# Late weights behind the first tile's probability writes, experts behind the readback of its band

## What was changed

Of SyncE's transfers, the second half of tile 0's probabilities and both reads of its band now come before any W1 section, and a wait for the second read (`band_loaded[1]`) is put ahead of the first sections; the sections then go in three groups of two. GpSimd does its copies first, then sends the first part of the late weights (Wo of layer 0 and the router) and the first row once the probabilities of tile 0 are written, and its two W1 sections once both halves of the band are read back. GpSimd's waits for `rel_loaded` go. The step lists of TensorE, VectorE and ScalarE are new. TensorE's list gets `heat 7`, a single 128x256 product of ones into a free bank. The diff is cut: of the step lists, only the first lines of TensorE's.

```diff
--- before.py
+++ after.py
@@ -53,7 +53,7 @@
 CENTRED_AT = 26
 FREE_BANK = 2
 WIDE = (BIT_EPS / 127.0) ** 2
-PARTS_LOADED = (2, 3, 3, 4, 6, 8)
+PARTS_LOADED = (2, 4, 6, 8)
 EXPERTS_BY_POOL = PARTS_LOADED[0]
 WAIT_FOR_QUERIES = 1
...
-    scores 0, keys0 1, scores 2, values0 0, probs_T 0, scores 4, probs_T 1, probs_T 2, scores 6, keys1 0, scores 8, values1 0, probs_T 3, scores 10,
-    weigh 0, inverse 0, probs_T 4, probs_T 5, probs_T 6, probs_T 7, scores 13, weigh 1, inverse 1, probs_T 8, band_T 0, probs_T 9, probs_T 10, rel_v 0,
-    probs_T 11, out0 0, inverse 2, weigh 2, probs_T 12, probs_T 13, ffn_in 0, router 0, probs_T 14, probs_T 15, experts 0, weigh 3, inverse 3, up 0,
...
+    scores 0, keys0 1, scores 2, values0 0, scores 4, probs_T 0, probs_T 1, scores 6, keys1 0, scores 8, values1 0, probs_T 2, probs_T 3, scores 10,
+    inverse 0, probs_T 4, heat 7, probs_T 5, probs_T 6, weigh 0, probs_T 7, scores 13, band_T 0, inverse 1, probs_T 8, weigh 1, probs_T 9, probs_T 10,
+    rel_v 0, probs_T 11, out0 0, weigh 2, inverse 2, probs_T 12, probs_T 13, ffn_in 0, router 0, probs_T 14, probs_T 15, experts 0, weigh 3, inverse 3,
...
-SIDE_BY_SIDE = {0: 2, 2: 2, 4: 2, 6: 2, 8: 2, 10: 3, 13: 3, 16: 3, 19: 3, 22: 2, 24: 2, 26: 3, 29: 3}
+SIDE_BY_SIDE = {0: 2, 2: 2, 4: 2, 6: 2, 8: 2, 10: 3, 13: 3, 16: 3, 19: 3, 22: 2, 24: 1, 25: 2, 27: 2, 29: 3}
...
@@ -450,28 +450,27 @@
                 for section in range(PARTS_LOADED[slot], PARTS_LOADED[slot + 1]):
                     load_expert(sp, section % E, section // E)
             write_probs(0)
+            write_probs(1)
+            read_band(0)
+            read_band(1)
             for half in range(2):
                 sp.wait_ge(k0_ready[half], 1)
             sp.wait_ge(q0_ready, 2)
             sp.wait_ge(pool_consts, 2)
+            sp.wait_ge(band_loaded[1], 16)
             load_experts(0)
-            write_probs(1)
-            read_band(0)
-            load_experts(1)
-            read_band(1)
             for m in range(T):
                 sp.dma_start(mask_u8[:, m, :], tile(mask, m)).then_inc(mask_loaded, 16)
-            load_experts(2)
-            write_probs(2)
             sp.wait_ge(b1_zeroed, 1)
             for i in range(PARTS):
                 sp.wait_ge(b1_split, 2 * i + 1)
                 sp.dma_start(b1_parts[ROWS * i:ROWS * i + E, :], b1_cut[:, i, :]).then_inc(b1_ready, 16)
+            write_probs(2)
+            load_experts(1)
             read_band(2)
-            load_experts(3)
             write_probs(3)
             read_band(3)
-            load_experts(4)
+            load_experts(2)
             sp.dma_start(rows[:, 1:, :].rearrange("p r d -> p (r d)"), rows_in[D:].partition_broadcast(P)).then_inc(rows_loaded[1], 16)
             sp.wait_ge(v0_psum, 1)
             sp.wait_ge(k1_psum, 1)
@@ -521,12 +520,6 @@
                              setup("of_head_v").unsqueeze(1).unsqueeze(3).broadcast_to([P, 3, H8, DK]), ALU.mult).then_inc(pool_consts, 1)
             Gp.tensor_tensor(mxv[:, :, :].rearrange("p g (h d) -> p g h d", h=H8), setup("mxv_plus").rearrange("p (g d) -> p g d", g=G).unsqueeze(2).broadcast_to([P, G, H8, DK]),
                              setup("of_head_x").rearrange("p (g h) -> p g h", g=G).unsqueeze(3).broadcast_to([P, G, H8, DK]), ALU.mult).then_inc(pool_consts, 1)
-            for loaded in rel_loaded:
-                pool.wait_ge(loaded, 16 * RG)
-            for e in range(EXPERTS_BY_POOL):
-                load_expert(pool, e, 0)
-            pool.dma_start(late_mem[:, 0:LATE_FIRST], late[:, 0:LATE_FIRST]).then_inc(late_loaded[0], 16)
-            pool.dma_start(rows[:, 0, :], rows_in[0:D].partition_broadcast(P)).then_inc(rows_loaded[0], 16)
             Gp.tensor_copy(v0[:, :, :, DK:ROWS], step_v.unsqueeze(2).broadcast_to([P, T, H, STEPS])).then_inc(steps_ready, 1)
             Gp.memset(b1_parts[:, :], 0.0).then_inc(b1_zeroed, 1)
             Gp.memset(oh[:, :], 0.0).then_inc(oh_zeroed, 1)
@@ -538,6 +531,14 @@
                     pool.wait_ge(b1_split, 2 * i + 1)
                     Gp.tensor_tensor(b1_sb[:, :], b1_sb[:, :], b1_cut[:, i, :], ALU.subtract).then_inc(b1_split, 1)
                     pool.wait_ge(b1_split, 2 * i + 2)
+            for written in w_written[:C]:
+                pool.wait_ge(written, 16 * RG)
+            pool.dma_start(late_mem[:, 0:LATE_FIRST], late[:, 0:LATE_FIRST]).then_inc(late_loaded[0], 16)
+            pool.dma_start(rows[:, 0, :], rows_in[0:D].partition_broadcast(P)).then_inc(rows_loaded[0], 16)
+            for loaded in band_loaded[:C]:
+                pool.wait_ge(loaded, 16)
+            for e in range(EXPERTS_BY_POOL):
+                load_expert(pool, e, 0)
             pool.wait_ge(mask_loaded, 16 * T)
             Gp.tensor_scalar(mask_add[:, :, :], mask_u8[:, :, :], MASKED, None, ALU.mult).then_inc(pool_order, 1)
             pool.wait_ge(pool_order, 1)
```

More of the change, by code:

```diff
@@ L119 @@
 PE_ORDER = steps("""
-    scores 0, keys0 1, scores 2, values0 0, probs_T 0, scores 4, probs_T 1, probs_T 2, scores 6, keys1 0, scores 8, values1 0, probs_T 3, scores 10,
-    weigh 0, inverse 0, probs_T 4, probs_T 5, probs_T 6, probs_T 7, scores 13, weigh 1, inverse 1, probs_T 8, band_T 0, probs_T 9, probs_T 10, rel_v 0,
-    probs_T 11, out0 0, inverse 2, weigh 2, probs_T 12, probs_T 13, ffn_in 0, router 0, probs_T 14, probs_T 15, experts 0, weigh 3, inverse 3, up 0,
-    band_T 1, up 1, rel_v 1, up 2, up 3, out0 1, up 4, up 5, ffn_in 1, up 6, up 7, router 1, down 0, experts 1, down 1, up 8, up 9, up 10, l1_in 0,
@@ new lines @@
+    inverse 0, probs_T 4, heat 7, probs_T 5, probs_T 6, weigh 0, probs_T 7, scores 13, band_T 0, inverse 1, probs_T 8, weigh 1, probs_T 9, probs_T 10,
+    rel_v 0, probs_T 11, out0 0, weigh 2, inverse 2, probs_T 12, probs_T 13, ffn_in 0, router 0, probs_T 14, probs_T 15, experts 0, weigh 3, inverse 3,
+    up 0, band_T 1, up 1, up 2, rel_v 1, up 3, out0 1, up 4, up 5, ffn_in 1, up 6, up 7, router 1, down 0, experts 1, down 1, up 8, up 9, up 10, l1_in 0,
+    up 11, l1_q 0, up 12, scores 16, up 13, up 14, up 15, probs_T 16, scores 19, down 2, down 3, probs_T 17, probs_T 18, probs_T 19, inverse 4,
@@ L128 @@
+    scores 22, weigh 4, probs_T 20, l1_in 1, l1_q 1, probs_T 21, probs_T 22, scores 24, scores 25, probs_T 23, scores 27, inverse 5, probs_T 24, weigh 5,
+    scores 29, probs_T 25, probs_T 26, probs_T 27, out1 0, inverse 6, probs_T 28, weigh 6, probs_T 29, probs_T 30, probs_T 31, inverse 7, weigh 7,
+    out1 1, bit_T 0, bit 0, bit_T 1, bit 1
 """)
 DVE_ORDER = steps("""
-    scores 0, keys0 1, scores 1, scores 2, scores 3, probs_T 0, scores 4, scores 5, scores 6, scores 7, values0 0, probs_T 2, scores 8, scores 9,
@@ L131 @@
[L131 to L134, removed]
@@ L135 @@
-    scores 25, probs_T 23, inverse 5, scores 26, scores 27, scores 28, probs_T 24, unload 5, probs_T 25, probs_T 26, scores 29, scores 30, sums 6,
-    scores 31, inverse 6, probs_T 28, probs_T 29, out1 0, sums 7, unload 6, x3_stats 0, inverse 7, unload 7, quantise 0, out1 1, x3_stats 1, bit_T 0,
-    quantise 1, bit_T 1, finish 0, finish 1
+    scores 0, scores 1, keys0 1, scores 2, scores 3, scores 4, scores 5, scores 6, scores 7, probs_T 0, values0 0, scores 8, scores 9, sums 0, probs_T 2,
+    probs_T 3, inverse 0, scores 10, scores 11, scores 12, unload 0, band_T 0, sums 1, probs_T 6, inverse 1, scores 13, unload 1, scores 14, scores 15,
@@ new lines @@
+    sums 2, rel_v 0, probs_T 11, out0 0, ffn_stats 0, inverse 2, unload 2, ffn_in 0, sums 3, router 0, experts 0, band_T 1, inverse 3, unload 3, rel_v 1,
+    out0 1, ffn_stats 1, ffn_in 1, router 1, experts 1, ffn_out 0, l1_stats 0, l1_in 0, l1_q 0, scores 16, scores 17, scores 18, scores 19, scores 20,
+    scores 21, sums 4, ffn_out 1, l1_stats 1, l1_in 1, inverse 4, scores 22, scores 23, l1_q 1, sums 5, scores 24, scores 25, probs_T 23, unload 4,
+    inverse 5, scores 26, scores 27, scores 28, unload 5, probs_T 24, probs_T 25, scores 29, probs_T 26, scores 30, sums 6, scores 31, inverse 6,
@@ L138 @@
+    probs_T 28, out1 0, unload 6, probs_T 29, sums 7, x3_stats 0, inverse 7, unload 7, quantise 0, out1 1, x3_stats 1, bit_T 0, quantise 1, bit_T 1,
+    finish 0, finish 1
 """)
 ACT_ORDER = steps("""
-    scores 0, scores 1, scores 2, scores 3, probs_T 1, scores 4, scores 5, scores 6, scores 7, scores 8, scores 9, keys1 0, scores 10, probs_T 4,
-    probs_T 5, values1 0, probs_T 7, scores 11, scores 12, probs_T 8, band_T 0, probs_T 9, probs_T 10, scores 13, scores 14, scores 15, probs_T 12,
-    ffn_in 0, probs_T 13, probs_T 14, probs_T 15, band_T 1, gelu 0, ffn_in 1, gelu 1, l1_in 0, scores 16, gelu 2, gelu 3, scores 17, scores 18,
@@ L143 @@
-    scores 19, probs_T 16, probs_T 17, probs_T 18, probs_T 19, scores 20, scores 21, l1_in 1, scores 22, probs_T 20, scores 23, probs_T 21, probs_T 22,
+    scores 0, scores 1, scores 2, scores 3, scores 4, scores 5, scores 6, scores 7, probs_T 1, keys1 0, scores 8, scores 9, values1 0, probs_T 4,
```

(3 more changed lines are left out.)

## What the kernel has to compute

```python
x = x + L0_xattn(layernorm(x), ctx, ctx)      # with relative positions
x = x + L0_ffn(layernorm(x))                  # 4 experts, top 1, then a layer norm
x = x + L1_xattn(layernorm(x), ctx, ctx, mask)  # causal
x = x + L1_ffn(layernorm(x))                  # 8-bit activations, ternary weights

# L0_xattn
rel_k = rel_k_table[ids]; rel_v = rel_v_table[ids]   # ids = clip(k - q, -16, 16) + 16
logits = einsum('bhqd,bhkd->bhqk', q, k) + einsum('bhqd,qkd->bhqk', q, rel_k)
w = softmax(logits)
x = einsum('bhqk,bhkd->bhqd', w, v) + einsum('bhqk,qkd->bhqd', w, rel_v)
return x @ Wo.T + bo

# L0_ffn
expert_idx = argmax(x @ W_router)
h = gelu(einsum('th,ehi->tei', x, W1) + b1)          # W1: 4 x 256 x 1024
y = einsum('te,tei->ti', onehot(expert_idx), h) @ Wo + bo + x
return layer_norm(y, ln_gamma, ln_beta)
```

## The kernel as it stood

| what | value |
| --- | --- |
| measured, median of 3 runs | 135.16 us (134.9 to 135.49) |
| the profiled execution: time, span of its slowest core | 134.96 us, 133.2 us |
| spans of cores 0 to 7 | 132.7, 129.1, 132.8, 129.1, 131.4, 133.2, 131.6, 127.5 us |
| mean granted TensorE clock, cores 0 to 7 | 0.983, 0.988, 0.960, 0.988, 0.970, 0.970, 0.972, 0.989 |
| TensorE busy | 118.1 us (89%), 1010 matmuls |
| VectorE, ScalarE, GpSimd busy | 76.8, 67.6, 34.0 us |
| memory read and written | 11.24 MB, 2.87 MB: 106 GB/s over the span |

### Its profile

One profiled execution on the slowest core, in us unless ns is written; L12 is line 12 of the kernel. 1 busy time (PEld: TensorE's weight loads), 2 busy tenths in 40 slices (PEclk: granted clock), 3 DMA queues, 4 the chain that ended last, 5 costly groups with the idle time before them and its releaser, 6 DMA issues. The chain is left out here.

```text
span 133.2 us, 2904 instructions; the slowest of 8 cores (127.5 to 133.2 us)
## 1 busy us (share of the span) xinstructions
PE 118.1 (89%) x1010; PEld 99.8 (75%) x1010; DVE 76.8 (58%) x314; ACT 67.6 (51%) x199; POOL 34.0 (26%) x57
## 2 busy tenths in 40 slices
PE   7979999998891998975999999999999998989841
PEld 7968777777671986865999998999898766757520
DVE  5837379999933947422004224713820777979972
ACT  4047147999791792503301110022176997999650
POOL 8779600019400821000041000270000023042320
PEclk9999999999999599999999999999999999999985
DMA  4894575656994848638993000000000000000002
GB/s 116 176 320 145 132 138 203 155 148 145 246 353 96 250 89 149 242 82 194 335 341 135 0 5 2 0 2 0 5 0 0 0 5 0 2 2 5 0 0 79
DMA packets 8954, 14.31 MB, mean 107 GB/s; under 512 B 1804, under 2 KB 5132, under 8 KB 8940
## 3 DMA queue, kind: packets, MB, share of 16 engines
q1 hardware_dynamic: 8188, 12.23, 33.4%
q0 software_dynamic: 416, 1.45, 4.0%
q10 hardware_dynamic: 336, 0.45, 1.2%
HBM read 11.24 MB, written 2.87 MB: 106 GB/s over the span
## 5 line engine op out<-in xcount | busy, mean ns | idle before, releaser
L645 ACT ACTIVATE rel<-sm,mx 128x256 f32<-128x256 f32 (+1 forms) x48 | 24.4, 547 | 6.2 <-DVE mx L795 6.1
L795 DVE CUSTOM_DVE_ANT_0 sm<-PS,rel 128x256 f32<-128x256 f32 x32 | 18.0, 630 | 0.0
L494 POOL TENSOR_TENSOR rs<-rs,minus_half 128x1 f32<-128x1 f32 x10 | 5.9, 587 | 41.0 <-DVE rs L720 40.8
L947 PE MATMUL PS<-w,w_mem 128*128 128x128 f32 x128 | 15.7, 278 | 0.0
L947 PE MATMUL PS<-rel,w_mem 128*128 128x128 f32 x128 | 15.6, 278 | 0.0
L947 PEld LDWEIGHTS PS<-w,w_mem 128*128 128x128 f32 x128 | 14.9, 192 | 0.2
L947 PEld LDWEIGHTS PS<-rel,w_mem 128*128 128x128 f32 x128 | 14.9, 192 | 0.1
L1078 PE MATMUL PS<-const_mem,rel 128*128 128x128 f32 x80 | 13.5, 296 | 1.2 <-ACT rel L645 0.7
L795 DVE CUSTOM_DVE_ANT_0 sm<-PS,mask_add 128x256 f32<-128x256 f32 (+1 forms) x32 | 9.6, 352 | 6.8 <-issue 6.8
L588 ACT ACTIVATE wt<-PS 128x512 f32<-128x512 f32 (+1 forms) x21 | 11.3, 558 | 4.1 <-PE PS L1078 3.8
L1078 PEld LDWEIGHTS PS<-const_mem,rel 128*128 128x128 f32 x80 | 10.0, 166 | 3.8 <-issue 2.0
(11 more groups left out here) (175 smaller groups left out, 217.9 us busy)
## 6 DMA issues: line engine op xcount, KB each, us to landing
w_mem<-in_w SPq DMA_DIRECT2D x6, 512.0 KB, 6.6
w_mem<-in_w POOLq DMA_DIRECT2D x2, 512.0 KB, 8.4
wf_mem<-in_wf SPq DMA_DIRECT2D x1, 1024.0 KB, 11.4
band<-w_scr SPq DMA_DIRECT2D x4, 192.0 KB, 3.4
late_mem<-in_late SPq DMA_DIRECT2D x1, 768.0 KB, 12.3
rel<-e_scr SPq DMA_DIRECT2D x4, 158.0 KB, 3.5
w_scr<-w SPq DMA_DIRECT2D x8, 79.0 KB, 4.5
w_scr<-rel SPq DMA_DIRECT2D x8, 79.0 KB, 4.7
```

Of the source, the lines that this page charges most:

```text
L494: Gp.tensor_tensor(rs[:, n:n + 1], rs[:, n:n + 1], minus_half[:, :], ALU.pow).then_inc(rs_ready, 1)
L645: ins = A.activation(dst, sm[:, n % S_RING, i, 0:nk], ACT.Exp, bias=mx[:, a, h:h + 1], scale=-1.0, accum_out=sums[:, a, h:h + 1])
L795: ins = V.tensor_tensor_reduce(out=sm[:, n % S_RING, i, 0:nk], in0=bank(n % S_RING)[:, i * S:i * S + nk], in1=added, scale=1.0, scalar=3.0 ...
L947: ins = TE.matmul(dst, lhsT, rhs, start=i == 0, stop=i == len(pairs) - 1, **kw)
```

## Expected

It took tile 0's probabilities' way through device memory as the bound, where the change acts. Closing the wait and clock dip gave 135.2 - 4.6 + 1.3 = 131.9 us; it predicted 131.8 us, range 129.8 to 134.4 us.

## On the chip

The kernel now needs 1.3% more time.

The changed kernel takes 136.25 us (median of 10 runs, 135.46 to 137.42) against 135.48 us for the kernel before, measured with it (10 runs, 133.53 to 137.43). The ratio is 1.013, with a 95% interval of 1.009 to 1.017. The profiled execution took 135.85 us, with a span of 134.1 us on its slowest core, number 5.

The account below looks back on a forecast made before the run.

Parts of the forecast that it names:

- The change closes the wait for tile 0's band: At TensorE's masked-band transposes: band estimated 4 to 5 us earlier, closing the 2.94 us wait for VectorE's masking.
- the 4.6 us: On core 5's path, up to 2.94 us of band wait plus 1.7 us of slowed clock, counted as gained.
- some comes back: Return put at 1.3 us, for the mask's later place, differing cores and W1 sections starting some 8 us later.
- the mask behind the first sections: On GpSimd: mask goes out behind readback and first sections, though needed before the first-row sum for out0; within 1.3 us.
- the strongest way to the other side: Squeezed weights land mask, row or sections late; TensorE idles 3 us or more, clock falls, 136.5 us; slower chance 0.13.
- TensorE's clock falls behind an idle stretch: Behind tile 0's band wait: granted clock 0.55 from 43 to 46 us, 0.91 to 50 us, costing 1.7 us.
- the three cores without a dip before: Only three cores lack the clock dip, ending at 127.5 to 129.1 us against 131.4 to 133.2 us for five.
- slack at `up`: At the W1 product: sections start some 8 us later, with slack taken to suffice.

## Looking back

### Why the prediction was wrong

The prediction was 131.8 us (its sum gives 131.9), with a chance of 0.13 for slower by over 0.5%; measured were 136.25 us, 1.3% (0.9 to 1.7%) above the kernel before.

- **The main cause is the mask.** In the changed kernel SyncE issues the mask, 64 KB, right behind two sections of the expert weights, and GpSimd adds two more at the same time: 2 MB. It lands 9.4 to 11.6 us after its issue instead of 2.8 to 3.0 us (core 5; medians of the eight cores 8.5 to 10.5 instead of 2.9 to 3.5 us). GpSimd works in order: behind the mask stand the mask's own arithmetic and then the sum of X and the first output row, needed by the first tile's output. VectorE waits 7.5 us for that sum, and the copies that TensorE needs stand behind it in VectorE's order. TensorE is idle for 6.9 us on that core, 5.3 to 7.3 us on the eight. With the mask issued ahead of the sections it lands in 3.5 us (slowest core), the gap is gone on all eight, and the kernel takes 135.08 us, ratio 0.989 (0.981 to 0.997) to the kernel before, where the changed kernel has 136.25 us and 1.013. With only the sum taken ahead of the mask it takes 134.49 us, ratio 0.983 (0.972 to 0.993). The changed kernel was not run again beside these two, so what these edits win back is 0.9 and 1.3% by the medians, 2.4 and 3.0% by the ratios. With three sections put ahead of the mask in the kernel before and nothing else changed, that kernel takes 139.59 us, ratio 1.033, and TensorE gets a like gap of 3.2 to 5.5 us, though this also puts sections ahead of the second tile's probability writes. The Trainium skill, DMA: Bandwidth & Descriptors, section "Queues, rings and completion order", says that on each DMA engine the descriptors of one issuing engine's row are consumed in ring order, and that the completion signal lands only after every earlier write of that DMA engine, across its queues. These landings agree with it: 10.5 us behind the sections, 3.5 us ahead of them. No run separates what SyncE's own two sections do to the mask from what GpSimd's two do.

- **The change closes the wait for tile 0's band (the probabilities around the diagonal of the 128 queries worked first, written to device memory and read back): right.** The band's transposes start at 36.90 us instead of 42.81, with no idle time ahead, and the reads hold SyncE's queue for 1.70 us instead of 7.56. The forecast was 4 to 5 us earlier; it was 5.9 (core 5).

- **Of the 4.6 us put on closing that wait and the clock dip behind it, some comes back, put at 1.3 us: the step that failed.** On core 5 TensorE was 5.8 us ahead at the product of the attention's output and 1.3 us behind at the transposes that follow the gap, so 7.0 us came back, and the slower clock behind it came on top. At the first product with W1 that core is 3.5 us late (60.87 against 57.37 us); the 1.84 us that it waited there for the second tile's band before then fall away, and its span ends 0.9 us longer. The prediction named the mask behind the first sections as a return, and the strongest way to the other side was this very gap of 3 us or more, with 136.5 us. It was given too small a size and chance. The slack was there to be read in the trace of before, core 5:

```profile
46.13 1.27 POOL L550 TENSOR_TENSOR X<-X,rows 128x512 f32<-128x512 f32 x1
...
50.09 0.42 DVE L856 TENSOR_TENSOR X<-PS,X 128x256 f32<-128x256 f32 x1
```

GpSimd's sum ended at 46.13 + 1.27 = 47.40 us and VectorE used it at 50.09 us, 2.7 us later. The change drew that use forward by 6.1 us, to 44.0 us, where VectorE did it once the mask was on time (slowest core of that run), and put the end of the sum back by 3.8 us, to 49.95 + 1.25 = 51.20 us. That makes 6.1 + 3.8 - 2.7 = 7.2 us, close to the 7.5 us that VectorE waited.

- **TensorE's clock falls behind an idle stretch, which the prediction read from the kernel before: seen again, and larger.** On core 5 the granted clock is 0.57 from 50 to 55 us, 0.50 from 55 to 60 us, the level of 1.2 GHz, and 0.90 from 60 to 65 us, after TensorE had been busy for 1.02 of the 5 us before. From its restart at 52.9 us that is an estimated 2.1 x 0.5 + 5 x 0.50 + 5 x 0.10 = 4.0 us of full-speed work, against 1.7 us for the dip before, which the forecast had counted as gained. The Trainium skill, TensorE: Matmul & The Clock Gate, section "What's actually happening", has the half rate as the state of an idle engine and a gate set by how busy it has been; the trace agrees. The forecast set the three cores without a dip before, at 127.5 to 129.1 us, against the other five. Instead all eight dip, at mean clocks of 0.950 to 0.957 and spans of 131.4 to 134.1 us: those three have lost the full clock too.

- **The W1 sections have slack at `up`, the product with W1, taken to suffice: no wait for them was seen.** They start 6.3 us later on SyncE's queue and 5.6 us later on GpSimd's (34.42 against 28.15 and 34.91 against 29.32 us), where some 8 us were forecast. With the sum ahead of the mask or the mask ahead of the sections, TensorE waits 0.3 us or less at `up`, and for VectorE.

- **Not in the prediction: tile 1's band.** With the mask issued ahead of the sections, TensorE reaches `up` at 51.28 us instead of 57.37 (slowest cores), and then stands 2.7 to 6.9 us for the band of tile 1, the 128 queries worked second. That wait, 5.58 us on the slowest core, would be enough for what was missing when 135.08 us came out and not some 131 us; no run took it away, so this is argued and not shown. With two further sections moved in front of that band's writes the kernel took 136.90 us. The run with the sum first shows the mask's other hold: the inverse root of the layer norm, also GpSimd's, waits behind it, and TensorE still stands 4.7 us on the slowest core.

- **The new step lists, not priced in the prediction, do not cost the time; they seem to gain.** Alone, with the old transfers, they took 133.99 us, ratio 0.983 (0.974 to 0.992); the new transfers with the old lists took 136.96 us, ratio 1.011 (1.007 to 1.016). The gain rests on four executions of 133.40 to 135.33 us, which overlap those of the kernel before beside them (134.27 to 137.87 us), so its size is loose, and what in the lists gains is open. The new lists with the old transfers and the new lists with the new transfers and the sum ahead of the mask end at the same ratio, 0.983. So the new transfers, even with their worst wait mended in this way, gained nothing measurable over the old ones (134.49 against 133.99 us): of the 4.6 us forecast from them, none was kept.

### What to carry to other kernels

Before weights are pushed behind a critical transfer, list every small transfer that is now issued behind them, find who waits for it, and subtract: the slack here was 2.7 us, the transfer came 3.8 us later, and the gain itself drew its use forward by 6.1 us. On an engine that works in order, a wait for data that is needed late (here the mask, not used before layer 1) holds up everything behind it, so what is needed first goes ahead of it, or the small transfer goes ahead of the large ones. When a wait is closed, look for the next transfer on the same path, since it will be needed earlier by what was gained.

### What the runs showed that was not expected

- A transfer of 64 KB issued 4.1 us earlier than before reached its consumer 3.8 us later, with 2 MB sent just ahead of it and beside it: it landed 10.5 us after its issue instead of 2.9 us.
- SyncE's queue itself was held longer when more had gone out ahead: four writes of 79 KB took it 1.8 us in the kernel before (core 5), and 8.38 us (slowest core; 5.3 to 10.8 us on the eight) when four sections of its own and two of GpSimd's stood ahead of them. That the bytes ahead are what holds it is argued from this order, and was not tested by itself.
- Two edits for one cause, the sum ahead of the mask and the mask ahead of the sections, end within 0.6 us of each other (134.49 and 135.08 us) by different next waits: the layer norm's root on GpSimd, and tile 1's band.
